# Gated cross-attention and routed spline layer: the running slice extremes move from GpSimd to VectorE, and the last steps get an order of their own

## The diff under test

- The candidates on GpSimd go. VectorE folds the extremes in itself, in the step of lag 3: `CAND = max(RUN, V)`, then a masked copy of `CAND` to `RUN` where `OH` is set. Lag 4 and its step go with it.
- On GpSimd, `x_rstd` (`RX`) stands ahead of `split_context` in every step.
- `XS` has two buffers; `YA` and `YC` have three.
- When batch 15 is at lag 1, the gather is split in two around the reciprocals and low probabilities, and `slices` and `run_slices` stand at the end of the step.
- When batch 15 is at lag 2, the one-hots and table rows of batch 14 go between the signs (after h3 and h5) and not after them.
- The `y0` rows of the last three batches are made by ScalarE after its steps, not by GpSimd in the steps.

```diff
-LAGS = range(-1, 5)
+LAGS = range(-1, 4)
...
-                names.sort(key=lambda name: name[0] != "h")
+                names = ["h0", "h1", "h2", "h3", "oht", "h4", "h5", "look", "h6", "h7"]
...
                     wait_apart(pool, gathered, b + 1, p_apart)
-                    chain.link(nc.gpsimd.tensor_tensor(Y1[:, :, :], XS[:, :, :], wide(YS[:, k, :]), ALU.mult))
+                    if b > 0:
+                        wait_apart(pool, y0s_done, b, p_apart)
+                    nc.gpsimd.tensor_tensor(Y1[:, :, :], XS[:, b % 2, :, :], wide(YS[:, k, :]),
+                                            ALU.mult).then_inc(y1_ready, 1)
+                    wait_apart(pool, y1_ready, b + 1, p_apart)
                     nc.gpsimd.tensor_tensor(Y0S[:, bass.ds(R * b, R), :], Y1[:, :, :], wide(MEAN[:, k, :]),
                                             ALU.add).then_inc(y0s_done, 1)
-            def candidates(st):
-                if st.on(4):
-                    k = st.slot(4)
-                    wait_apart(pool, slice_done, st.batch(4) + 1, p_apart)
-                    if st.after(4, 1):
-                        wait_apart(pool, cand_ready, 2 * st.batch(4), p_apart)
-                    chain.link(nc.gpsimd.tensor_scalar(PEN[:, :, :], OH[:, k, :, 0, :], -1.0, BIG,
-                                                       ALU.add, ALU.mult))
-                    wait_apart(pool, ran, st.batch(4) + 1, p_apart)
-                    for w in range(2):
-                        chain.mark(nc.gpsimd.tensor_tensor(
-                            CAND[:, w, :, :], OH[:, k, :, 0, :],
-                            V[:, st.batch(4) % 2, w, :].unsqueeze(2).to_broadcast([P, R, NT]), ALU.mult))
-                    chain.wait()
-                    for w in range(2):
-                        nc.gpsimd.tensor_tensor(CAND[:, w, :, :], CAND[:, w, :, :], PEN[:, :, :],
-                                                ALU.add).then_inc(cand_ready, 1)
             def first_output(st):
                 if st.on(2):
                     k = st.slot(2)
                     chain.mark(nc.gpsimd.tensor_tensor(IR[:, :], WV[:, 1, :], RR[:, 1, :], ALU.mult))
                     chain.link(nc.gpsimd.tensor_tensor(MR[:, :], RR[:, 0, :], MEAN[:, k, :], ALU.mult))
-                    chain.mark(nc.gpsimd.tensor_tensor(YS[:, k, :], IR[:, :], YA[:, :], ALU.mult))
-                    chain.link(nc.gpsimd.tensor_scalar(YC[:, :], MR[:, :], NTG2[:, 0:1], 0.0, ALU.mult, ALU.add))
-                    for i in range(R):
+                    chain.mark(nc.gpsimd.tensor_tensor(YS[:, k, :], IR[:, :], YA[:, k, :], ALU.mult))
+                    chain.link(nc.gpsimd.tensor_scalar(YC[:, k, :], MR[:, :], NTG2[:, 0:1], 0.0, ALU.mult, ALU.add))
+                    if st.batch(2) >= NB - KEPT:
+                        pool.wait_ge(p_chain, chain.base + chain.local).then_inc(y0_factors, 1)
+                    for i in range(R if st.batch(2) < NB - KEPT else 0):
...
                 first_rows(st)
                 coefficient(st)
                 centre_context(st)
-                y0_slices_of(st)
-                candidates(st)
-                first_output(st)
+                if last_at(st, 2):
+                    y0_slices_of(st.previous())
+                if last_at(st, 1) or last_at(st, 2):
+                    first_output(st)
+                if not last_at(st, 1):
+                    y0_slices_of(st)
+                if not (last_at(st, 1) or last_at(st, 2)):
+                    first_output(st)
+                x_rstd(st)
                 split_context(st)
-                x_rstd(st)
                 chain.end(st)
...
+            def kept_output(b, n):
+                for i in range(R):
+                    if i == 0:
+                        act.wait_ge(y0_factors, n + 1)
+                        act.wait_ge(normed, (R - 2) * (b + 1))
+                        act.wait_ge(normed_last, b + 1)
+                    rows = X[:, b % 4, i, :]
+                    nc.scalar.activation(rows, rows, ACT.Identity, bias=YC[:, b % 3, i:i + 1],
+                                         scale=YA[:, b % 3, i:i + 1]).then_inc(y0_kept, 1)
...
                     take_h(st, c)
+                    if last_at(st, 2) and c == 3:
+                        take_onehots(st)
+                    if last_at(st, 2) and c == 5:
+                        take_look(st)
...
-                if last_at(st, 2):
-                    take_onehots(st)
-                    take_look(st)
             steps(act, step)
+            for n, b in enumerate(range(NB - KEPT, NB)):
+                kept_output(b, n)
...
+                    if last_at(st, 2) and c == 3:
+                        turn_onehot(st)
+                    if last_at(st, 2) and c == 5:
+                        look_up(st)
...
-                if last_at(st, 2):
-                    turn_onehot(st)
-                    look_up(st)
...
+            def gather(st, levels):
+                if st.on(3):
+                    rows, b = normed_rows(st, 3), st.batch(3)
+                    for n in levels:
                         width = HALF >> n
                         for h, half in enumerate((slice(0, R // 2), slice(R // 2, R))):
-                            chain.wait(apart=True, value=ready[h])
+                            chain.wait(apart=True, value=half_ready[h])
                             chain.mark(nc.vector.copy_predicated(
                                 rows[:, half, D - width:D],
                                 KBITS[:, half, n:n + 1].to_broadcast([P, R // 2, width]),
                                 rows[:, half, D - 2 * width:D - width]))
-                            ready[h] = chain.local
-                    chain.wait()
-                    if st.after(3, 1):
-                        dve.wait_ge(y0s_done, st.batch(3))
-                    nc.vector.tensor_copy(XS[:, :, :], rows[:, :, D - DS:D]).then_inc(gathered, 1)
+                            half_ready[h] = chain.local
+                    if levels[-1] == 5:
+                        chain.wait(value=half_ready[1])
+                        if st.after(3, 2):
+                            dve.wait_ge(y0s_done, b - 1)
+                        nc.vector.tensor_copy(XS[:, b % 2, :, :], rows[:, :, D - DS:D]).then_inc(gathered, 1)
...
-                    if st.after(3, 2):
-                        wait_apart(dve, cand_ready, 2 * (b - 1), v_apart)
-                    chain.mark(nc.vector.tensor_reduce(V[:, b % 2, 0, :], XN[:, rows, :], AX_X, ALU.max))
-                    nc.vector.tensor_reduce(V[:, b % 2, 1, :], XN[:, rows, :], AX_X, ALU.min,
+                    chain.mark(nc.vector.tensor_reduce(V[:, 0, :], XN[:, rows, :], AX_X, ALU.max))
+                    nc.vector.tensor_reduce(V[:, 1, :], XN[:, rows, :], AX_X, ALU.min,
                                             negate=True).then_inc(slice_done, 1)
-            def take_candidates(st):
-                if st.on(4):
-                    dve.wait_ge(cand_ready, 2 * (st.batch(4) + 1))
-                    dve.wait_ge(ran, st.batch(4) + 1)
-                    nc.vector.tensor_tensor(RUN[:, :, :, :].rearrange("p w i t -> p (w i t)"),
-                                            RUN[:, :, :, :].rearrange("p w i t -> p (w i t)"),
-                                            CAND[:, :, :, :].rearrange("p w i t -> p (w i t)"),
-                                            ALU.max).then_inc(ran, 1)
+            def run_slices(st):
+                if st.on(3):
+                    b = st.batch(3)
+                    dve.wait_ge(slice_done, b + 1)
+                    dve.wait_ge(ran, b + 1)
+                    chain.link(nc.vector.tensor_tensor(CAND[:, :, :, :], RUN[:, :, :, :],
+                                                       V[:, :, :].unsqueeze(3).to_broadcast([P, 2, R, NT]), ALU.max))
+                    chosen = OH[:, st.slot(3), :, 0, :].bitcast(U16).unsqueeze(1).to_broadcast([P, 2, R, NT])
+                    nc.vector.copy_predicated(RUN[:, :, :, :], chosen, CAND[:, :, :, :]).then_inc(ran, 1)
             def step(st):
                 chain.begin(st)
                 softmax_bias(st)
-                pick_and_gather(st)
+                if last_at(st, 2):
+                    last_row(st)
+                pick(st)
+                if last_at(st, 1):
+                    gather(st, range(0, 2))
+                else:
+                    gather(st, range(0, 6))
                 if st.static and st.number() == 2:
                     tables()
                 reciprocals(st)
                 low_probs(st)
+                if last_at(st, 1):
+                    gather(st, range(2, 6))
                 if not last_at(st, 2):
                     last_row(st)
                 x_stats(st, 0)
-                slices(st)
+                if not last_at(st, 1):
+                    slices(st)
+                    run_slices(st)
                 add_readout(st, 0)
                 add_readout(st, 1)
```

(62 more changed lines are left out.)

## The computation

```python
x = x + tanh(g_xattn) * attend(layernorm(x), ctx, mask)      # softmax over the context rows
h = layernorm(x); xn = layernorm(h) * gamma + beta
tile_idx = best tile of the best cluster, from sign(xn) @ signatures      # per token
x_slice = xn[token, 16 features of tile_idx]
tok_min, tok_max = x_slice.min(1), x_slice.max(1)
tile_min[t], tile_max[t] = extremes of tok_min, tok_max over all tokens that picked tile t
u = clip((x_slice - tile_min[tile_idx]) / (tile_max - tile_min + 1e-8)[tile_idx], 0, 1 - 1e-6)
delta = (bases + slopes * frac(16 * u)) * output_scale        # row and grid cell of the tile
out = x + tanh(g_ffn) * (h + delta scattered to the slice)
```

## Where the time went without the edit

| | us |
|---|---|
| time, median of 3 | 598.65 (598.65 to 601.64) |
| profiled execution, its own time | 599.09 |
| span of the profiled execution | 597.3 |
| PE busy | 463.5 (78%) |
| POOL (GpSimd) busy | 459.9 (77%) |
| DVE (VectorE) busy | 456.9 (76%) |
| ACT (ScalarE) busy | 358.4 (60%) |

### One profiled run, no edit

How to read it: one execution, slowest core, us unless ns; L and a number is a source line. 1 busy time by engine, 2 the same in 40 slices (tenths; PEclk the granted TensorE clock), 3 DMA queues, 4 the chain that set the end, 5 groups by cost and what they waited for, 6 DMA issues and landing times.

```text
span 597.3 us, 11004 instructions
## 1 busy us (share of the span) xinstructions
PE 463.5 (78%) x3576; PEld 372.3 (62%) x3576; DVE 456.9 (76%) x1071; ACT 358.4 (60%) x675; POOL 459.9 (77%) x617
## 2 busy tenths in 40 slices
PE   1999999999999989998989899999837732654400
PEld 1988788878778777887877778778625511221100
DVE  3339798979797978779797979797974575999990
ACT  1468779777877768686778777877635610223200
POOL 2244978898888989888888888888988483567784
PEclk9999999999999999899999999999957765789855
DMA  7741445261816253443436170712000000000082
GB/s 286 260 177 37 156 163 222 97 246 80 311 60 260 103 215 143 176 158 162 157 161 240 79 284 34 283 40 104 2 1 1 1 1 1 5 3 6 7 333 98
DMA packets 19387, 76.88 MB, mean 129 GB/s; under 512 B 6064, under 2 KB 7040, under 8 KB 17280
## 3 DMA queue, kind: packets, MB, share of 16 engines
q1 hardware_dynamic: 17376, 75.73, 33.1%
q0 software_dynamic: 1664, 0.43, 0.4%
q10 hardware_dynamic: 288, 0.00, 0.0%
HBM read 42.17 MB, written 33.98 MB: 127 GB/s over the span
## 4 chain that ended last, share of the span: by engine, by line
POOL 39%; PE 23%; DVE 16%; issue 16%; ACT 3%; DMA 1%; POOLq 1%; ACTq 0%; DVEq 0%
POOL X L675 7%; PE PS L967 7%; POOL CTXL L573 5%; PE PS L980 4%; DVE XH L1528 4%; PE PS L946 3%; POOL out_dram L709 3%; POOL CTXH L571 3%; POOL RR L591 3%; POOL CAND L656 2%; DVE XH L1519 2%; PE PS L1031 2%; POOL RX L682 2%; POOL CAND L651 2%; POOL XH L613 2%
## 5 line engine op out<-in xcount | busy, mean ns | idle before, releaser
L967 PE MATMUL PS<-CT,XT 128*128 128x128 f32 x1024 | 139.5, 283 | 1.7 <-ACT XT L746 1.7
L967 PEld LDWEIGHTS PS<-CT,XT 128*128 128x128 f32 x1024 | 127.2, 196 | 7.7 <-ACT XT L746 3.8
L746 ACT ACTIVATE SG<-PS,GB 128x512 f16<-128x512 f32 x128 | 99.2, 778 | 45.7 <-PE PS L980 44.6
L1325 DVE SCALAR_TENSOR_TENSOR X<-PS,COEF,X 128x512 f32<-128x512 f32 x128 | 93.1, 739 | 22.3 <-PE PS L1033 20.8
L1354 DVE COPY_PREDICATED XH<-KBITS,XH 128x1024 f32<-128x1024 int32 (+2 forms) x192 | 90.7, 544 | 3.5 <-DVE XH L1354 0.4
L980 PE MATMUL PS<-IDENT,XH 128*128 128x128 f32 x512 | 81.5, 285 | 11.0 <-issue 9.9
L709 POOL DMA_INDIRECT out_dram<-XH,IDX x52 | 61.7, 1186 | 31.7 <-DVE XH L1538 17.4
L1372 DVE BATCH_NORM_STATS2 ST<-X 128x6 f32<-128x512 f32 x128 | 81.7, 682 | 4.2 <-DMA X<-in_x_dram 4.2
L675 POOL TENSOR_SCALAR X<-X,YA,YC 128x1024 f32<-128x1024 f32 x64 | 80.4, 1273 | 4.8 <-POOL YC L665 4.8
L746 ACT ACTIVATE XT<-PS 128x512 f32<-128x512 f32 x128 | 74.1, 600 | 16.4 <-PE PS L946 14.7
L980 PEld LDWEIGHTS PS<-IDENT,XH 128*128 128x128 f32 x512 | 63.3, 146 | 29.0 <-issue 15.5
(11 more groups left out here) (167 smaller groups left out, 877.0 us busy)
## 6 DMA issues: line engine op xcount, KB each, us to landing
X<-in_x_dram SPq DMA_DIRECT2D x16, 2048.0 KB, 7.8
out_dram<-X SPq DMA_DIRECT2D x64, 512.0 KB, 3.0
CTX<-in_ctx_dram SPq DMA_DIRECT2D x16, 512.0 KB, 8.2
out_dram<-XH,IDX POOLq DMA_INDIRECT x52, 2.1
SLOPE<-L_ffn_spline_slopes_dram SPq DMA_DIRECT2D x1, 64.0 KB, 4.8
XN<-_L_ffn_spline_bases_dram SPq DMA_DIRECT2D x1, 64.0 KB, 2.2
XN<-L_ffn_spline_slopes_dram SPq DMA_DIRECT2D x1, 64.0 KB, 2.3
G<-in_g_xattn_dram ACTq DMA_DIRECT2D x1, 0.5 KB, 3.0
```

The lines of the kernel that those rows point to most:

```text
L746: nc.scalar.activation(out, source, function, **more).then_inc(bank_free, 1)
L967: mm = nc.tensor.matmul(keys[:, i, :], XT[:, c % 4, i * P:(i + 1) * P], CT[:, c, :], start=False, stop=(c == NC - 1 and i == R - 1))
L1325: nc.vector.scalar_tensor_tensor(X[:, k, i, cols], OB[n % 2], COEF[:, i:i + 1], X[:, k, i, cols], ALU.mult, ALU.add, accum_out=OSUM[:, i, ...
```

## A guess before measuring

Full steps were taken as bound by a 28.0 us loop through VectorE and GpSimd, gaining nothing; the end gains 2 + 2.3 + 6.5 + 3, about 13.8 us, with 1 us back: 586.0 us, range 574.0 to 596.0.

## Timing with the edit

The edit saved 1.7% of the run time.

| | before | after |
|---|---|---|
| time, median of 4 | 598.74 us (598.65 to 601.64) | 589.86 us (588.65 to 590.35) |
| span of the profiled execution | 597.3 us | 588.5 us |
| POOL busy | 459.9 us (77%) | 401.2 us (68%) |
| DVE busy | 456.9 us (76%) | 488.4 us (83%) |

The ratio is 0.9834, 95% interval 0.9813 to 0.9855: 8.9 us faster, inside the forecast range, 3.9 us above the forecast time.

The account below looks back on a forecast made before the run.

Parts of the forecast that it names:

- The full steps gain next to nothing: Middle of the pipeline: the 13 or so full steps of 28.0 us gain nothing, plus or minus half a microsecond each.
- this loop: Full steps: NMR to statistics of x 14.1 plus about 1, RX 1.5, split 4.1, statistics of X 7.3: 28.0 us.
- The prediction's other case, 603 us: Full steps: split beside VectorE's gather slows both, 1.3 us more in each of 13 steps, 17 us; no own chance given.
- The wait for the table rows: Pick of batch 15: the 4.80 us wait goes, net about 2 us after the signs' own delay.
- The gather without GpSimd's y0 rows beside it: Gather of batch 15: 7.77 us beside the y0 rows should become 5.5 without them; 2.3 in the sum.
- The two rounds of candidates after the gather: Between last gather and final reduction: 489.24 to 498.70 shrinks to slices and one fold, about 3 us; 6.5 in the sum.
- The readouts of the last batch 3 us earlier: Batch 15 at lag 1: additions start an estimated 3 us earlier, through earlier RX and slices put behind them.
- ScalarE's twelve rows: End of the kernel: they should just be done before the first spline unit, so 1 us back.

## Afterwards

### Why the prediction was right, and where its terms were off

**The main cause.** The change made the kernel 8.9 us faster (598.74 to 589.86 us), all of it in the last steps: from the statistics of the last batch to the final reduction of the extremes 35.2 us passed before and 22.9 us after. In the steps before, the changed kernel lost 3.7 us, although 3.4 us of GpSimd's work per step were gone. The reason is the other half of the change to GpSimd's order: the reciprocal deviation of x ahead of the split of the context. With that pair put back in the old order and all else as changed, the kernel took 560.16 us, so the swap costs 29.7 us (29.4 by the two ratios to the kernel before, 0.9834 and 0.9344), more than three times what the whole change won.

**The full steps gain next to nothing: right, and the loop is there, with a second branch that the prediction did not have.** The prediction held that the pace would pass from GpSimd's own work to a loop (NMR, the last of GpSimd's statistics of X, then VectorE's row, slices, fold and additions up to the statistics of x, then on GpSimd RX, the split, the statistics of X, NMR), that this loop would be 28.0 us, and that GpSimd's savings would turn into a wait. It measured 27.5 to 27.6 us, against 28.0 to 28.1 before (a gain at the edge of the half microsecond that was allowed), and GpSimd waited 2.7 us per step for VectorE's statistics of x (27.0 us in ten steps). The terms: 14.3 us from NMR to those statistics (15.1 forecast, though the two new operations took 1.74 us and not 1: the row and the slices ahead of them ran with less delay), 1.6 for RX and its forerunner (1.5), 3.7 for the split (4.1), 7.9 from the split to the end of NMR (7.3). In the run with the old order the step fell to 25.8 us, which shows that the place of the split, and not the amount of work on any engine, held it at 27.5.

From the end of the split two branches lead to VectorE's normalised row, and they are equally long. One is the forecast one, GpSimd's statistics of X to the end of NMR (249.51 to 257.38). The other is VectorE's own order: its small operation `NBIAS` (the bias of the softmax), 0.16 us in the kernel before and 2.20 us in this step, ends only with the split, at 249.53, and from there pick, gather and `PTL` fill VectorE to 257.33. In all middle steps NMR ends 0.05 to 0.06 us after `PTL`. Between a step of the changed kernel and one with the old order, no operation and no wait of VectorE differs by more than 0.1 us except `NBIAS` (1.9 to 2.2 us against 0.16), which differs by about as much as the steps do (1.7 us). That the split costs these 1.7 us per step is shown; over which of the two branches it does so was not taken apart.

**What the swap does.** Before, the split was done while VectorE was still at its additions, and RX followed it; the statistics of X then started at once. After the swap GpSimd, with time to spare, waits for the statistics of x first and only then does 3.7 us of work that waits for nothing of the sort, with the statistics of X, which are on the loop, behind it. In the kernel before, where the candidates still fill GpSimd, the same swap alone made it 4.1% slower (623.4 us): it costs there too, and TensorE's granted clock fell in six of ten middle steps, the longer ones (29.4 to 30.6 us, against 28.0 to 28.7 at full clock).

The prediction's other case, 603 us, had the split run beside VectorE's gather and slow it. The two do not meet: the split ended at 249.51 and took 3.6 us, the gather started at 250.83 and took 5.58 us, as before (5.57). What the split met was `NBIAS`.

**The first steps: not in the prediction.** It took the step of 28.0 us for all full steps. But in the first ones, with few batches in flight, GpSimd had time to spare even before: its split was done ahead of the wait for VectorE (7.07 us in step 1), and NMR of batches 0, 1 and 2 came at 58.1, 83.9 and 108.6 us, some 25 us apart. After the swap the split stands behind that wait from the first step, and they came at 61.5, 91.4 and 118.9. This put the kernel 10.3 us behind at once; 11 steps of 0.48 us less gave 5.3 us of it back. That is the largest term missed. In the run with the old order NMR of batch 2 was back at 109.4 us.

Some 2.5 us of the 10.3 went with TensorE's clock. With the later rows TensorE waits 2.23 us for GpSimd at 65 us, where the kernel before has no such wait, and from 68 to 72 us its granted clock was 0.50 of full speed (1.2 GHz). In the run that differs only in the `y0` rows of the last three batches, the first steps are the same code, the wait was as long, the clock stayed at full speed, and NMR of batch 2 came at 116.4 us, 7.8 us behind the kernel before. In the two other runs with the swap the clock fell as in the changed kernel. The wait in the changed kernel, and in that run:

```profile
65.67 0.63 PE L987 MATMUL PS<-IDENT,XH 128*128 128x128 f32 x4 [2.23 <-POOL XH L614]
66.23 0.63 PE L983 MATMUL PS<-IDENT,XH 128*128 128x128 f32 x4 [2.25 <-POOL XH L614]
```

**The last steps, term by term.** The wait for the table rows: forecast 2 us net, measured 3.6 from NMR of the last batch to its pick (16.6 to 13.0 us); with the table rows alone put back behind the signs the wait was 4.70 us again and 4.1 us of time were lost. The gather without GpSimd's y0 rows beside it: forecast 2.3, measured 2.24 (7.77 to 5.53 us). The two rounds of candidates after the gather: forecast 6.5, measured 6.5 (9.47 us from `XS` to the reduction before, 2.94 after). These three sum to 12.4 us, which is all that was won between NMR of the last batch and the reduction.

**The readouts of the last batch 3 us earlier: wrong in size.** Slices no longer stand ahead of the additions, and RX was thought to come earlier. But from NMR of batch 14 to that of batch 15 only 1.3 us were won (19.6 to 18.3 us). RX of batch 15 came 1.1 us later than before (436.8 against 435.8), since the step before had begun 5 us late, and the additions, freed of the slices, waited 2.29 us for the coefficient, which GpSimd makes only after its rows. They began 3.5 us after NMR of batch 14, against 4.3 before, so 0.8 us earlier and not 3:

```profile
452.41 0.75 DVE L1334 SCALAR_TENSOR_TENSOR X<-PS,COEF,X 128x512 f32<-128x512 f32 x1 [2.29 <-POOL COEF L605]
```

**ScalarE's twelve rows: 1 us forecast, 0.1 measured.** They took 13.68 us and ended as the first spline unit needed ScalarE; from the reduction to the first spline copy 7.98 us passed, against 7.86 before. With these rows put back on GpSimd the kernel took 592.83 us, 3.0 us more, though with a wide spread (589.79 to 595.73).

**What was luck.** Up to NMR of the last batch the forecast had the kernel 3 us ahead, and it was 3.7 behind; from there to the end it had 9.8 us, and 12.5 were won. The two misses have opposite signs, so the forecast time came out closer than its parts. The chances were also too sure, if faster means by 2% or more: 0.87 for faster and 0.07 for the same, where the gain, though clear of the noise, was 1.5% by the medians and 1.7% by the ratio.

**What the busy shares would have said.** The Trainium skill, Perfetto Trace Analysis, section "Identifying the Most-Contended Engine", takes the busy share of VectorE, ScalarE and GpSimd as the sign of which engine binds. Here GpSimd's share fell from 77% to 68% for 1.5% of time, and the order of two of its items was worth 29.7 us; the shares of this kernel, three engines within 2%, did not show that.

### What to carry to other kernels

Work taken off the engine that sets the pace is worth only what the next loop leaves: write that loop down, item by item, before moving anything, and look for an item in it that waits for nothing there. On an in-order engine, work whose inputs are long there belongs ahead of a wait, and not between the wait and what the next step needs; here 3.7 us of such work behind a wait cost 1.7 us in every full step and 7 to 10 us in the first ones. Check the first and last steps apart from the middle: the same swap cost most where the engine had been idle.

### What the runs showed of the hardware that was not expected

- VectorE's `NBIAS`, 128x4, took 0.16 us before and 1.9 to 2.2 us in the middle steps after. In the step shown it started at 247.33 and ended at 249.53, with GpSimd's `CTXL` running from 247.11 to 249.51. With the split ahead of RX again it took 0.16 to 0.17 us in all batches. The Trainium skill, SBUF — State Buffer, section "Who interferes with whom", says that a VectorE instruction with two SBUF inputs contends with a GpSimd instruction that reads SBUF, and that the one that comes second is blocked until the first has ended; the trace agrees.
- The other way round a wait was longer than one instruction: GpSimd's `MEAN`, 0.23 us by itself, took 4.55 us beside VectorE's gather of twelve masked copies (5.62 us in all), in one batch of the kernel before with the swap alone. The same section of the Trainium skill tells of a lock held for one whole instruction; this wait spanned most of a run of copies. In eleven other batches of that run `MEAN` took about 1.2 us; what decides between the two was not tried.
- Behind a wait of TensorE of the same length (2.2 us, at 65 us) its granted clock fell to 0.50 of full speed in the profiled execution of the changed kernel and stayed at full speed in that of the run with the `y0` rows back on GpSimd. The step in which it fell took 28.2 us from RX to RX, the other 25.1.
